# Regrouped value products at the end of attention, a later scaled copy, 16-bit halves for the first transposes, and rounding constants made on GpSimd

## The edit

In the feed-forward stage the rounded x carries an offset, so that the lower 16 bits of each f32 hold the integer; TensorE transposes these 16-bit halves in place of the f32. The maxima of the first three column groups become one reduction. The scaled copy of a finished tile stands later in ScalarE's order. In the drain the value groups stand between single score products, the results of unit NG-2 have a PSUM bank of their own (bank 3), and the maximum of the fp8 weight is taken in quarters in the last four units with row scores; the statistics of the last rows are taken in three pieces (384, 64, 64 columns) in place of two (384, 128). In the fp8 stage the groups are 1, 1, 2, ..., 2, 1, 1 tiles; VectorE takes the exponents three groups ahead, GpSimd makes the constants from them, VectorE adds and subtracts; ScalarE scales 8 tiles ahead in place of 6.

```diff
-def round_apart(v, y, t, mg):
-
-
-    v.tensor_scalar(t.bitcast(I32), y.bitcast(I32), 0x7F800000, None, ALU.bitwise_and)
-    v.drain()
-    v.tensor_scalar(mg, t, 2.0 ** -6, 1.5 * 2.0 ** 20, ALU.max, ALU.mult)
-    v.drain()
-    v.tensor_tensor(t, y, mg, ALU.add)
-    return v.drain()
-
-
-def round_e4m3(v, y, t, mg, o):
-
-    round_apart(v, y, t, mg)
-    return v.tensor_tensor(o, t, mg, ALU.subtract)
...
-    OUT = ps[:, 7, :]
+    OUTS = lambda w: ps[:, 3, :] if w == NG - 2 else ps[:, 7, :]
...
                     act.wait_ge(xt_ps, i + 1)
-                    act.activation(XQT[:, i % 2, :, :], TC.rearrange("p (a b) -> p a b", a=KT), ACT.Copy, bias=-R32).then_inc(xt_ok, 1)
+                    act.activation(XQT[:, i % 2, :, :], TC.bitcast(I16)[:, 0:D].rearrange("p (a b) -> p a b", a=KT), ACT.Copy,
+                                   bias=-LOW).then_inc(xt_ok, 1)
...
-                    if down and c == 1:
-                        scaled_rows(i - 4)
...
                     if trans:
                         act.wait_ge(zt_ps, 4 * (i - 2) + c + 1)
...
                         act.activation(SG[:, c % 2, :], Gp, ACT.Silu, scale=m["GS"][:, i:i + 1]).then_inc(sg_ok, 1)
                     if down and c == 0:
                         squares(i - 4)
-                    if down and c == 1:
-                        scaled_rows(i - 4)
                     if quant and c in (1, 2):
                         quantise(i - 3, c + 1)
                     if quant:
...
                     if trans:
                         act.wait_ge(y_ps, 4 * (i - 2) + c + 1)
                         act.activation(YC[:, c, :], Y[:, c % 2, :], ACT.Copy).then_inc(yc_ok, 1)
+                    if down and c == 1:
+                        scaled_rows(i - 4)
...
-                        if n == 8 and quot:
+                        if quot and n == (8 if head else 10 if u == NG else 6):
...
-                        ins = pe.transpose(TC[:, k * P:(k + 1) * P], XQ[:, k * P:(k + 1) * P], m["EYE"])
+                        low = XQ[:, k * P:(k + 1) * P].bitcast(BF16).rearrange("p (f two) -> p f two", two=2)[:, :, 0]
+                        ins = pe.transpose(TC.bitcast(BF16)[:, k * P:(k + 1) * P], low, m["EYEB"])
...
-                        if quot and (t, j) in ((0, 1), (0, 3), (1, 3)):
+                        if head and quot and (t, j) in ((0, 1), (0, 3), (1, 3)):
                             late({(0, 1): 1, (0, 3): 2, (1, 3): 3}[t, j])
+                        if not head:
+                            drained(u, G * t + j)
                     if u == 2 and t == 1:
                         normal_turned(NT - 1)
-                    if quot and t == 2:
-                        pe.wait_ge(o_ok, u - 2)
-                        for q in range(TB):
-                            ins = pe.transpose(OUT[:, q * P:(q + 1) * P], OT[:, q * P:(q + 1) * P], m["EYE"])
-                        ins.then_inc(ot_ps, 1)
-                if main:
+                    if head and quot and t == 2:
+                        sums_back(u)
+                if head and main:
                     values(u - 2, (g - 2) % KV, b if g >= 2 else b - 1, 0)
+
+            def sums_back(u):
+
+                pe.wait_ge(o_ok, u - 2)
+                for q in range(TB):
+                    ins = pe.transpose(OUTS(u - 3)[:, q * P:(q + 1) * P], OT[:, q * P:(q + 1) * P], m["EYE"])
+                ins.then_inc(ot_ps, 1)
+
+            def drained(u, n):
+
+                last = lambda w, t: values(w, w % KV, w // KV, t)
                 if u == NG:
-
-                    pe.wait_ge(wa_ok, 1)
-                    pe.transpose(ps[:, 0, 0:P], WA[:, 0:1].broadcast_to([P, P]), m["EYE"]).then_inc(wa_ps, 1)
+                    if n == 1:
+                        pe.wait_ge(wa_ok, 1)
+                        pe.transpose(ps[:, 0, 0:P], WA[:, 0:1].broadcast_to([P, P]), m["EYE"]).then_inc(wa_ps, 1)
+                    if n in (2, 5, 8):
+                        last(NG - 3, (n + 1) // 3)
+                    if n == 11:
+                        sums_back(u)
+                    if n in (13, 15):
+                        last(NG - 2, (n - 13) // 2)
+                elif u == NG + 1:
+                    if n in (1, 4):
+                        last(NG - 2, 2 + n // 4)
+                    if n == 8:
+                        sums_back(u)
+                    if n in (10, 13, 15):
+                        last(NG - 1, (n - 10) // 2)
+                elif n == 0:
+                    last(NG - 1, 3)
+                    sums_back(u)
...
-                v.tensor_scalar(XQ, XS, QB - 1, R32, ALU.min, ALU.add).then_inc(xq_ok, 1)
-
-            def magnitude(k, c):
-
-                v.wait_ge(yc_ok, 4 * k + c + 1)
-                v.tensor_reduce(YM[:, c:c + 1], YC[:, c, :], AX.X, ALU.max, apply_absolute_value=True)
+                v.tensor_scalar(XQ, XS, QB - 1, R32 + LOW, ALU.min, ALU.add).then_inc(xq_ok, 1)
+
+            def magnitude(k, few):
+
+                v.wait_ge(yc_ok, 4 * k + few[-1] + 1)
+                v.tensor_reduce(YM[:, few[-1]:few[-1] + 1], YC[:, few[0]:few[-1] + 1, :], AX.XY, ALU.max, apply_absolute_value=True)
 
             def inner_scale(n):
 
                 k = slice(n, n + 1)
-                magnitude(n, 3)
-                v.drain()
-                v.tensor_reduce(t0, YM, AX.X, ALU.max)
+                magnitude(n, (3,))
+                v.drain()
+                v.tensor_reduce(t0, YM[:, 2:4] if n < NT - 1 else YM, AX.X, ALU.max)
...
-                    if trans and c:
-                        magnitude(i - 2, c - 1)
+                    if trans and not sums and c:
+                        magnitude(i - 2, (c - 1,))
+                    elif trans and c == 3:
+                        magnitude(i - 2, (0, 1, 2))
...
-                    v.tensor_reduce(WA[:, 0:1], wo_raw, AX.X, ALU.max, apply_absolute_value=True).then_inc(wa_ok, 1)
+                    v.tensor_reduce(WA[:, 0:1], WA[:, 4:8], AX.X, ALU.max).then_inc(wa_ok, 1)
                 if u == NG + 1:
                     first_columns()
-                    weight_split()
                 if u == NG + 2:
                     weight_rounded()
+                    second_columns()
...
+                        if u == NG:
+                            weight_split()
...
+                    if NG - 4 <= u < NG and c == 7:
+                        n = u - NG + 4
+                        v.tensor_reduce(WA[:, 4 + n:5 + n], wo_raw[:, n * D:(n + 1) * D], AX.X, ALU.max, apply_absolute_value=True)
+                        v.drain()
...
+            def columns(n, few, units):
+
+                X = m["X"][:, LAST, few]
+                v.wait_ge(add_ok, units)
+                for t in range(TB):
+                    v.bn_stats(st2[:, t, 6 * n:6 * n + 6], X[:, t, :])
+                v.tensor_reduce(HI[:, n, :], X, AX.X, ALU.max)
...
+    GROUPS = ((0, 1), (1, 2)) + tuple((i, i + 2) for i in range(2, NT - 2, 2)) + ((NT - 2, NT - 1), (NT - 1, NT))
...
+            def magic(n):
+                i, end = GROUPS[n]
+                pool.wait_ge(ex_ok, n + 1)
+                if i >= 8:
+                    pool.wait_ge(r_ok, sum(e <= end - 8 for _, e in GROUPS))
+                pool.tensor_scalar(MG[:, i % 8:i % 8 + end - i, :], T[:, i:end, :], 2.0 ** -6, 1.5 * 2.0 ** 20,
+                                   ALU.max, ALU.mult).then_inc(mg_ok, 1)
+
+            for n in range(4):
+                magic(n)
             pool.wait_ge(x_out, 16 * NT)
             for i in range(NT):
+                if i % 2 == 0 and 4 + i // 2 < len(GROUPS):
+                    magic(4 + i // 2)
...
+            def exponents(i, end):
+                v.wait_ge(y_ok, end)
+                v.tensor_scalar(T[:, i:end, :].bitcast(I32), YV[:, i:end, :].bitcast(I32), 0x7F800000, None, ALU.bitwise_and).then_inc(ex_ok, 1)
+
+            FIRST = 3
+            for i, end in GROUPS[0:FIRST]:
+                exponents(i, end)
+            for n, (i, end) in enumerate(GROUPS):
+                if n + FIRST < len(GROUPS):
+                    exponents(*GROUPS[n + FIRST])
+                few = slice(i % 4, i % 4 + end - i)
+                near = slice(i % 8, i % 8 + end - i)
+                v.wait_ge(mg_ok, n + 1)
+                v.tensor_tensor(T[:, i:end, :], YV[:, i:end, :], MG[:, near, :], ALU.add)
+                v.drain()
                 if i >= 4:
-                    v.wait_ge(yt_ps, i - 2)
-                two = slice(i % 4, i % 4 + 2)
-                round_e4m3(v, YV[:, i:i + 2, :], T[:, two, :], MG[:, two, :], YQ[:, two, :]).then_inc(r_ok, 1)
+                    v.wait_ge(yt_ps, end - 4)
+                v.tensor_tensor(YQ[:, few, :], T[:, i:end, :], MG[:, near, :], ALU.subtract).then_inc(r_ok, 1)
...
-            LEAD = 6
+            LEAD = 8
...
-                pe.wait_ge(r_ok, i // 2 + 1)
+                pe.wait_ge(r_ok, 1 + sum(end <= i for _, end in GROUPS))
```

(69 more changed lines are left out.)

## The computation

```python
def act_quant(x, bits=ACT_BITS):
    qb = float(2 ** (bits - 1))
    scale = qb / jnp.clip(jnp.max(jnp.abs(x), axis=-1, keepdims=True), EPS)
    xq = jnp.clip(jnp.round(x * scale), -qb, qb - 1) / scale
...
    gate = bitlinear(x, w_gate)
    up = bitlinear(x, w_up)
    intermediate = jax.nn.silu(gate) * up
    return h_bitlinear(intermediate, w_down)      # h_: a Walsh-Hadamard transform first
...
    scores = jnp.einsum('bkgsd,bktd->bkgst', qh, kh) * scale
    attn = jax.nn.softmax(scores, axis=-1) / DROPOUT
    out = jnp.einsum('bkgst,bktd->bkgsd', attn, vh)
...
def _quant_e4m3(t):
    amax = jnp.max(jnp.abs(t)).astype(jnp.float32)
    scale = jnp.maximum(amax / E4M3_MAX, 1e-12)
    fp8 = (t.astype(jnp.float32) / scale).astype(jnp.float8_e4m3fn)
...
    x = x + _L1_xattn_ref(_layernorm(x, axis=-1), ctx_512, ctx_512)
    x = x + _L1_ffn_ref(_layernorm(x, axis=-1), L1_ffn_weight)
```

## Where the time went without the edit

| what | us |
|---|---|
| time, median of 3 runs | 980.03 (977.56 to 984.02) |
| time of the profiled execution | 980.88 |
| its span | 978.8 |
| TensorE busy between 300 and 350 us (feed-forward) | 49.03 of 50 |
| VectorE, ScalarE, GpSimd busy there | 46.81, 39.09, 18.29 |
| VectorE, TensorE busy between 500 and 800 us (attention) | 251.83, 281.59 of 300 |
| start of the drain (last row maximum ends) | 899.6 |
| maximum of the fp8 weight, VectorE, in the first drain unit (L1434) | 2.27 |
| fp8 stage: first scaling on ScalarE, first rounding step on VectorE | 934.75, 936.30 |
| fp8 stage: rounding of two tiles on VectorE, from one to the next (936.30, 940.28, 944.25, ...) | 3.97 |
| fp8 stage: last rounding step on VectorE ends | 968.3 |

### One profiled run, no edit

One profiled execution on the slowest core, in us unless ns is written; L12 is line 12 of the kernel. 1 busy time (PEld: TensorE's weight loads), 2 busy tenths in 40 slices (PEclk: granted clock), 3 DMA queues, 4 the chain that ended last, 5 costly groups with the idle time before them and its releaser, 6 DMA issues. The chain is left out here.

```text
span 978.8 us, 14020 instructions
## 1 busy us (share of the span) xinstructions
PE 798.2 (82%) x4695; PEld 386.8 (40%) x4731; DVE 818.6 (84%) x1259; ACT 687.7 (70%) x1153; POOL 319.6 (33%) x513
## 2 busy tenths in 40 slices
PE   7302186688999999999787999999999999998744
PEld 3102155345666666666632333332333233322222
DVE  5889987499999999999676888889888888898785
ACT  3879769336787787787746777776777767766665
POOL 6153301200334434334235333333333333333224
PEclk9756598799999999999997999999999999999968
DMA  9403140000010110110951222333322331000068
GB/s 313 170 0 126 47 172 1 1 0 1 2 33 2 32 33 5 30 33 6 139 83 34 42 42 43 43 42 42 42 42 43 42 42 43 2 2 1 2 210 134
DMA packets 49527, 51.90 MB, mean 53 GB/s; under 512 B 7600, under 2 KB 38320, under 8 KB 48944
## 3 DMA queue, kind: packets, MB, share of 16 engines
q1 hardware_dynamic: 44080, 46.42, 20.6%
q0 software_dynamic: 5376, 4.59, 3.0%
HBM read 34.34 MB, written 16.25 MB: 52 GB/s over the span
## 5 line engine op out<-in xcount | busy, mean ns | idle before, releaser
L1421 DVE TENSOR_REDUCE mem<-ps 128x2 f32<-128x1024 f32 x256 | 305.7, 1221 | 62.0 <-PE ps L1163 56.8
L1020 ACT ACTIVATE mem<-ps 128x512 f32<-128x512 f32 x512 | 280.7, 610 | 109.1 <-PE ps L1142 105.8
L1142 PE MATMUL ps<-mem 99*128 99x512 bf16 x512 | 181.0, 386 | 9.1 <-ACT mem L1020 6.3
L1163 PE MATMUL ps<-mem 96*128 96x512 bf16 x512 | 155.0, 384 | 14.1 <-DVE mem L1421 13.7
L1179 PE MATMUL ps<-mem 128*32 128x512 f32 x1024 | 136.7, 608 | 0.0
L1142 PEld LDWEIGHTS ps<-mem 99*128 99x128 bf16 x512 | 49.0, 97 | 170.9 <-ACT mem L1020 110.6
L1339 DVE TENSOR_TENSOR mem<-mem 128x1024 f32<-128x1024 f32 x64 | 82.9, 1296 | 0.0
L1338 DVE TENSOR_TENSOR mem<-mem 128x1024 f32<-128x1024 f32 x64 | 77.9, 1217 | 0.2
L1119 PE MATMUL ps<-mem 128*128 128x128 f32 x512 | 72.6, 285 | 5.5 <-ACT mem L973 5.5
L1324 POOL TENSOR_TENSOR mem<-mem 128x256 f32<-128x256 f32 x32 | 25.2, 787 | 140.2 <-DVE mem L1458 140.2
L1110 PE MATMUL ps<-mem 128*128 128x512 bf16 x255 | 66.8, 384 | 4.8 <-DVE mem L1403 4.6
(11 more groups left out here) (242 smaller groups left out, 1359.6 us busy)
## 6 DMA issues: line engine op xcount, KB each, us to landing
mem<-q_parts SPq DMA_DIRECT2D x96, 128.0 KB, 4.1
q_parts<-mem SPq DMA_DIRECT2D x24, 256.0 KB, 3.2
mem<-in_x SPq DMA_DIRECT2D x4, 1024.0 KB, 9.9
mem<-in_L_ffn_w_gate SPq DMA_DIRECT2D x4, 1024.0 KB, 14.4
mem<-in_L_ffn_w_up SPq DMA_DIRECT2D x4, 1024.0 KB, 6.7
mem<-in_L_ffn_w_down SPq DMA_DIRECT2D x4, 1024.0 KB, 6.6
out<-mem SPq DMA_DIRECT2D x16, 256.0 KB, 3.0
out<-mem POOLq DMA_DIRECT2D x16, 256.0 KB, 3.9
```

What stands on the lines that cost most here:

```text
L1020: act.activation(PT[:, g % 2 * TB + n // G, n % G, :], ST[:, BANKS[n], :], ACT.Exp, scale=HD ** -0.5).then_inc(e_ok, 1)
L1142: pe.matmul(ST[:, BANKS[n], :], KS[0:ROWS, d, k, t * P:(t + 1) * P], QS[0:ROWS, d, G * k + j, :], start=True, stop=True).then_inc(st_ps, 1)
L1163: ins = pe.matmul(SM[half(u, c)][:, h, :], QS[0:KROWS, d, G * k + 2 * (c % 2) + h, t * P:(t + 1) * P], KS[0:KROWS, d, k, :], start=True, s ...
L1421: v.tensor_reduce(MX[:, g % 2, 2 * (c % 2):2 * (c % 2) + 2, c // 2:c // 2 + 1], SM[half(u, c)], AX.X, ALU.max, negate=True).then_inc(mx_ok, 1)
```

## Expected

The prediction took TensorE to limit the feed-forward stage and VectorE the fp8 stage, which becomes a ring with ScalarE; -3.5 + 2 - 4.5 + 5 = -1 us, forecast 978.5 us, 8 in 10 between 971 and 985.

## On the chip

Slower: a run takes 0.55% more time than it did.

| | before | after |
|---|---|---|
| time, median of 9 runs, us | 982.7 | 987.0 |
| ratio after to before, 95% interval | | 1.0055 (1.0032 to 1.0077) |
| span of the profiled execution, us | 978.8 | 989.4 |
| the 15th down product on TensorE begins at | 493.43 | 486.98 |
| last quotient of a unit with row scores begins on VectorE at | 896.56 | 893.65 |

The kernel became slower, by 0.55%. Up to the fp8 stage it is 5.9 us ahead, in the fp8 stage it loses 16.5 us in the profiled executions. (The profiled execution of after took 991.16 us, 4 us above its median; in medians the loss is smaller, see the first experiment.)

What follows compares the result with a forecast made beforehand.

Steps and rivals of the forecast that it cites:

- sum of -1 us: Whole kernel: -3.5 feed-forward, +2 attention units, -4.5 drain and +5 fp8 stage make -1 us.
- The feed-forward stage was to gain 3.5 us: Feed-forward stage, TensorE the limit: 16-bit transposes save about 0.2 us in each of 16 tiles, 3.5 us.
- the attention units to lose 2: Last four attention units: VectorE gets a quarter of the 2.27 us weight maximum each, 2 us lost.
- the drain to gain 4.5: Drain: three value groups move under the exponentials and the last column statistics halve, 4.5 us won.
- a ring with about 13 us of waits: Fp8 stage: VectorE's early exponents need tiles ScalarE scales after the previous group's transposed copy; waits come to 13 us.
- giving the 0.69 us step to GpSimd should save 6 us: Fp8 stage, VectorE the limit at about 4 us for two tiles: moving its 0.69 us step saves 6 us.
- Less 2 us for a last group of one tile: End of the fp8 stage: a last group of one tile in place of two saves 2 us.
- 5 us of loss: Fp8 stage in all: 13 us of waits, less 6 us saved, less 2 us for the last group.
- the two credits of 6 and 2 us: Fp8 stage savings: 6 us from the step given to GpSimd, 2 us from a last group of one tile.
- The way to the other side: Drain wins nothing, its chain moving with TensorE's total work, and the fp8 ring stays: 984 us; no separate chance given.

Runs made afterwards that it cites:

- the first experiment: The changed kernel with only the fp8 stage's function and helpers put back to those of the kernel before; 975.45 us, ratio to before 0.993.

## Looking back

### Why the prediction missed

The forecast was 978.5 us, a small gain; the kernel takes 987.0 us against 982.7. (Its sum of -1 us, from the 980.03 us known beforehand, comes to 979.0; this half microsecond decides nothing.) Point by point:

- The feed-forward stage was to gain 3.5 us, the attention units to lose 2, the drain to gain 4.5: 6 us in all. The fp8 stage begins 934.75 - 928.81 = 5.9 us earlier, and with the fp8 stage of the kernel before put back alone the kernel took 975.45 us, 7 us less than the kernel before beside it. That the sum came out is in part luck, as its parts missed in both directions. The first down product already began 1.4 us earlier. From the first to the 15th down product 251.72 us became 246.68 (5 us; the step was sized by the transposes alone, which give 0.2 us a tile, while a step in mid-stage went from 18.27 to 17.67 us and TensorE's idle time in 50 us from 1.0 to 0.3). The attention stage, from there to the last quotient, lost 3.5 us and not 2: the last four units with row scores, 13.2 us each, became 13.75, so 4 x 0.55 = 2.2 us; what took the other 1.3 us is open. The drain gained 3.0 us, not 4.5: two of the last four value groups moved forward and not three, so that 3.64 us of value products before the last sums became 2.00. Which edit of the feed-forward stage gave the rest was not tried.
- The fp8 stage was to become a ring with about 13 us of waits, some 4 us for a full one. It did: VectorE waits 2.03 + 4.32 + 4.31 + 2.03 = 12.7 us for tiles that ScalarE scales only after VectorE's own rounding has been transposed and copied (two full waits and two shorter ones, where three shorter ones were forecast). With the constants back on VectorE and the order kept, the same waits stood there and the kernel took 988.9 us, 13.5 us more than the 975.45 with the old stage. A small part of the full waits is TensorE's clock. TensorE had run one transpose of 0.48 us between 922.1 and 936.2 us, and its granted clock was 0.50 (1.2 GHz) from 930 to 955 us; in the kernel before it was back at 1.00 (2.4 GHz) from 950 us on. In the two full turns four transposes took 0.61 us and four products 1.91 us, later 0.40 and 1.03. An estimate from these rows is 0.6 us of each 4.3: 0.2 us more for the transposes, and 0.41 us that ScalarE stood for the product.
- **The step that failed is "giving the 0.69 us step to GpSimd should save 6 us".** It gave VectorE's time a price and GpSimd's none. The step of 0.69 us on VectorE (1024 columns) takes 3.6 to 4.2 us on GpSimd, 31.7 us in all, in one queue with 14.2 us of output DMAs. With the ring opened (exponents taken behind the rounding) and the constants left on GpSimd, VectorE waited 13.8 us for constants, ScalarE 14.9 us for output buffers to come free, and the stage took 57.9 us: GpSimd alone costs about as much as the ring alone (58.3 us). In place of -6 us this term is a second limit of the same length. Nor did VectorE's own turn get shorter: a full turn of the ring took 8.28 us with the constants on GpSimd and 8.37 us with them on VectorE, as the addition beside a constant took 2.06 us in place of 1.22.
- "Less 2 us for a last group of one tile" failed as well. With the ring open and the constants on VectorE the last rounding ends at 964.07 us and the span at 974.3: 10.2 us, where the kernel before needed 10.5. The chain that ended last in that run shows why:

```profile
962.69 0.70 ACT mem L1660
963.38 0.28 issue
963.67 3.61 DMA out<-mem
967.36 0.70 ACT mem L1660
```

  The last product's copy waits for one of the four output buffers, that is for a DMA to land. Rounding the last tile earlier did not shorten this.

The main cause of the slower time is the fp8 stage, and in it two limits side by side: the order on VectorE, which makes a ring with ScalarE, and the slow constants on GpSimd. With both the stage takes 60.6 us, with the ring alone 58.3, with the slow constants alone 57.9, with neither 45.0 us and the kernel 974.21 us. For this stage 5 us of loss were forecast, the ring's 13 less the two credits of 6 and 2 us; in medians it lost 11.6 us, so the credits did not come. Against the gain of 7 us elsewhere that leaves 4.6 us; 4.3 us were measured with the kernel before at 982.7 us in place of 982.4.

Even without the two flaws the rewritten stage (45.0 us) is no shorter than the old one (44.2 us with the other edits in place): with the constants on VectorE its work is the same 3.97 us for two tiles (exponents at 938.04 and 942.01 us).

The way to the other side that the prediction named was a drain that wins nothing beside the ring, for 984 us. The drain won 3.0 us; the loss came by GpSimd's constants, which that way does not name.

### What to carry to other kernels

When work moves to an idle engine, price it there, by that engine's own rows for the same form of operation; VectorE's 0.69 us was no guide to the 3.6 to 4.2 us on GpSimd, and the DMAs on that queue wait behind it. When a producer is made to run ahead in an engine's order, count the tiles: if its input needs the consumer's last output, the pipeline has become a ring, whatever the busy shares say. And if undoing one suspect brings nothing, undo the other and then both: two limits of nearly the same length hide each other, and each single run looks like an acquittal.

### What the runs showed of the hardware

In these runs the form of an operation sets GpSimd's time. A maximum and a multiplication with two constants took 1.91 us for 512 f32 columns with VectorE standing still (the row at 975.25 us of the kernel after); a multiplication and an addition in its place took 0.61 us at the least and 0.67 in the mean. VectorE takes 0.43 us for either of its two steps of 512 columns, the exponents and the constants. The Trainium skill, "GPSIMD Engine Reference", section "Engine selection", calls elementwise operations with one input on GpSimd roughly line-rate, a maximum among them. The traces agree roughly for multiply and add (1.4 times VectorE's time), and not for the form with a maximum, which took 4.4 times VectorE's time.

The other way round, VectorE lost time beside GpSimd: its addition of 1024 columns took 1.22 us with no constants on GpSimd and 2.06 us in the turns in which a constant began just ahead of it. This held for the slow form (2.06 at 948.97 us of the kernel after) and for the fast one (2.06 at 956.15 us of the run with multiply and add) alike, so in these turns the 0.77 us that VectorE was relieved of came back as 0.84 us. The exponent step of 512 columns, which has one input, lost as much: 1.26 us (at 965.42 us of the kernel after, a constant having begun at 964.95) in place of 0.43. In the slow form neither waited for the constant to end: the one that began at 948.40 us ran 4.14 us, and the addition beside it was done at 951.03. The Trainium skill, "GPSIMD Engine Reference", section "Key points", says that GpSimd shares its SBUF interfaces with VectorE and that they contend when a VectorE instruction has two SBUF inputs or runs in a 2-port mode. The addition has two inputs, and the trace agrees; whether the exponent step runs in such a mode no trace here shows.
